# Graph attention: all 800 tiles of source rows gathered by GpSimd, none picked by TensorE

## The diff under test

The gather takes all four tiles of every quad (`picks` is empty), and everything that belongs to the picks is taken out of the attention: the source numbers spread over partitions, the comparisons, the multiplications, the evictions, the stores, the reloads and the features' store and load. The buffers `nodes`, `srcs` and `picked` go with them. Ring, blocks and the number that the ring holds back stay.

```diff
@@ gather_quads is unchanged; it takes all four tiles of a quad that is not in picks
-def pass_quads(sp, g, now, staged, rows_in, here, kept, step_done, held, picks, lead, fetch, fetched, fetching):
+def pass_quads(sp, g, now, staged, rows_in, here, kept, step_done, held, picks=(), lead=0, fetch=None, fetched=None, fetching=None):
...
         def _(pool):
-            gather_quads(pool, table, rows, now, held_up, staged, kept, rows_in, PICKED)
+            gather_quads(pool, table, rows, now, held_up, staged, kept, rows_in)
...
-            pass_quads(sp, g, now, staged, rows_in, here, kept, weighted, HELD, PICKED, 2, fetch, fetched, fetching)
-            sp.wait_ge(mixed, len(CUTS) * (PICKS + 1))
-            sp.dma_start(ft[:, :], g.features).then_inc(returned, 16)
-            sp.wait_ge(returned, 16)
+            pass_quads(sp, g, now, staged, rows_in, here, kept, weighted, HELD)
...
-            def store_picked(t, bank=mixture):
-                act.wait_ge(mixed, len(CUTS) * (t + 2))
-                if not (isinstance(t, int) and t == 0):
-                    act.wait_ge(stored, landed(t - 1, len(PIECES)))
-                act.copy(picked, bank).then_inc(evicted, 1)
-                act.wait_ge(evicted, t + 1)
-                wide(act, store[bass.ds(t, 1), :, :].rearrange("a p f -> (a p) f"), picked, stored)
...
-            def pick(t, r, bank=mixture):
-                pe.wait_ge(noded, len(CUTS) * t + r + 1)
-                if r == 0 and not (isinstance(t, int) and t == 0):
-                    pe.wait_ge(evicted, t)
-                for w in range(*CUTS[r]):
-                    ins = pe.matmul(bank, hot_n[:, w, :], xr[:, w, :], start=w == 0, stop=w == WIN - 1)
-                ins.then_inc(mixed, 1)
...
-                    if picking and q:
-                        pick(PER * b + i - IDLE + FIRST, q - 1)
                     spread_rows(k + 1, GROUP * b + i + (q + 1) // AHEAD, (q + 1) % AHEAD, places[q])
...
-            def point(t, i, r):
-                lo, hi = CUTS[r]
-                dve.wait_ge(mixed, len(CUTS) * t + r + 1)
-                src = wide_srcs.rearrange("p (t e) -> p t e", e=P)[:, bass.ds(i, 1), :].broadcast_to([P, hi - lo, P])
-                dve.tensor_tensor(hot_n[:, lo:hi, :], src, each(nodes[:, lo:hi], P), ALU.is_equal).then_inc(noded, 1)
...
-            for t in range(FIRST):
-                for r in range(len(CUTS)):
-                    point(t, t, r)
             for w in range(0, WIN, FIVE):
...
@@ attention_rows, ahead of each layer
-            sp.dma_start(g.features, ft[:, :]).then_inc(moved, 16)
...
-            sp.wait_ge(moved, 16 * (2 * len(PIECES) + 1))
+            sp.wait_ge(moved, 16 * 2 * len(PIECES))
```

More of the change, by code:

```diff
@@ L662, in attention @@
         zs, rest = (flat[:, 0:FIVE * f].rearrange("p (w f) -> p w f", f=f) for f in (D, ROW))
-        places = (BT * HEADS, 2 * HALF * HEADS, 2 * HALF * ACCW, ROW)
+        places = (BT * HEADS, 2 * HALF * HEADS, 2 * HALF * ACCW)
         ends_at = [sum(places[:n + 1]) for n in range(len(places))]
         assert ends_at[-1] <= 2 * PAD
-        logit, bent, values, picked = (g.both.bitcast(F32)[:, e - n:e] for n, e in zip(places, ends_at))
+        logit, bent, values = (g.both.bitcast(F32)[:, e - n:e] for n, e in zip(places, ends_at))
         logit = logit.rearrange("p (s h) -> p s h", h=HEADS)
@@ L669, in attention @@
         values = values.rearrange("p (a j f) -> p a j f", a=2, f=ACCW)
-        nodes = sc.sb("nodes", [P, WIN])
-        srcs = sc.sb("srcs", [P, GROUP * P], F16)
-        hot_n = ft[0:P, :].rearrange("p (w e) -> p w e", e=P)
         hot = sc.sb("hot", [P, AHEAD, HALF * P], BF16)
@@ L692, in attention @@
         turn = sc.ps("turn", [128, 2, 512])
-        mixture = turn[0:P, 1, 0:ROW]
-        late = sums[:, 1, 256:256 + ROW]
-        wide_srcs = turn[0:P, 0, 0:GROUP * P]
         held_up_too = sc.sem("held_up_too")
-        srcs_in, laid, noded, mixed, evicted, stored, fetching, returned = (sc.sem(x) for x in ("srcs_in", "laid", "noded", "mixed", "evicted", "stored", "fetching", "returned"))
-        fetched = [sc.sem(f"fetched{n}") for n in range(RING // PICK)]
-        store = g.picked_rows
         names = ("held_up", "warm", "own_ready", "step", "soft", "here", "kept", "spread", "reduced", "scaled", "summed")
@@ L742, in widen, with weigh @@
                 act.copy(values[:, q % 2, :, D:ACCW], tail[:, bass.ds(HALF * AHEAD * i + HALF * q, HALF), :]).then_inc(tailed, 1)
[L744 to L751, removed]
-            def store_picked(t, bank=mixture):
-                act.wait_ge(mixed, len(CUTS) * (t + 2))
-                if not (isinstance(t, int) and t == 0):
-                    act.wait_ge(stored, landed(t - 1, len(PIECES)))
-                act.copy(picked, bank).then_inc(evicted, 1)
-                act.wait_ge(evicted, t + 1)
-                wide(act, store[bass.ds(t, 1), :, :].rearrange("a p f -> (a p) f"), picked, stored)
-            def weigh(b, picking):
+            def weigh(b):
                 act.wait_ge(shifted, b + 1)
                 act.activation(weight[:, :, :], weight[:, :, :], ACT.Exp).then_inc(exped, 1)
-                if picking:
-                    store_picked(PER * b + PER - 1 + FIRST, late)
                 act.wait_ge(weights_turned, b + 1)
@@ L768, in weigh @@
                 act.wait_ge(soft, SOFT * b + SOFT)
-            load_srcs(0, FIRST)
             for q in range(2):
                 load_spread(q, q)
-            lay(0, FIRST)
-            act.wait_ge(laid, 1)
-            load_srcs(FIRST)
-            for t in range(FIRST):
[L777 to L780, removed]
             def spreads(i):
@@ L784, in spreads @@
                     load_spread(AHEAD * i + q + 2, (q + 2) % AHEAD)
[L786 to L789, removed]
+            with act.Fori(0, GROUP) as i:
                 spreads(i)
-                store_picked(i - IDLE + FIRST)
-            spreads(GROUP - 1)
             for q in range(2):
                 load_hot(q, q)
-            weigh(0, True)
+            weigh(0)
             def group(b, i):
@@ L802, in group @@
                     load_hot(c + 2, (q + 2) % AHEAD)
[L804 to L822, removed]
+            with act.Fori(1, BLOCKS) as b:
                 with act.Fori(0, GROUP) as i:
                     group(b, i)
-                weigh(b, False)
+                weigh(b)
             last = TEAMS - BSTEPS
@@ L837, in _ @@
                 act.wait_ge(hot_t_in[q], landed(TEAMS // AHEAD))
-            act.wait_ge(stored, landed(PICKS - 1, len(PIECES)))
-            act.wait_ge(srcs_in, landed(LAST + 1))
         @block.tensor
@@ L843, in _ @@
             begin(pe, spread, closed)
-            pe.sem_inc(mixed, len(CUTS))
             def spread_rows(k, m, q, source):
@@ L869, in sum_rows, with softmax @@
                 ins.then_inc(closed, 1)
-            def pick(t, r, bank=mixture):
-                pe.wait_ge(noded, len(CUTS) * t + r + 1)
-                if r == 0 and not (isinstance(t, int) and t == 0):
-                    pe.wait_ge(evicted, t)
-                for w in range(*CUTS[r]):
-                    ins = pe.matmul(bank, hot_n[:, w, :], xr[:, w, :], start=w == 0, stop=w == WIN - 1)
-                ins.then_inc(mixed, 1)
[L879 to L883, removed]
+            def softmax(b, more=True):
                 hold(pe, summed, after(BSTEPS * b + BSTEPS - 1), held_up_too)
@@ L887, in softmax @@
                 ins.then_inc(turned, 1)
-                if late_pick is not None:
-                    hold(pe, accd, after(BSTEPS * b - 1), held_up_too)
-                    pick(late_pick, 0, late)
                 hold(pe, ends_ready, b + 1, held_up_too)
@@ L898, in softmax @@
                 ins.then_inc(carry_turned, 1)
-                if late_pick is not None:
-                    for r in range(1, len(CUTS)):
-                        pick(late_pick, r, late)
                 places = step_places(nc, pe, g, BSTEPS * b + BSTEPS + 1) if more else None
@@ L907, in softmax, with four_steps @@
                 pe.matmul(sums[:, 0, 256:256 + HEADS], slot[:, :], delta[:, :], start=True, stop=True).then_inc(weights_turned, 1)
-                if late_pick is not None:
-                    hold(pe, evicted, late_pick + 1, held_up_too)
                 return places
-            def four_steps(b, i, places=None, picking=True):
+            def four_steps(b, i, places=None):
                 for q in range(AHEAD):
@@ L918, in four_steps @@
                         places = step_places(nc, pe, g, k + 1)
-                    if picking and q:
-                        pick(PER * b + i - IDLE + FIRST, q - 1)
                     spread_rows(k + 1, GROUP * b + i + (q + 1) // AHEAD, (q + 1) % AHEAD, places[q])
-            for t in range(FIRST):
-                for r in range(len(CUTS)):
-                    pick(t, r)
             pe.wait_ge(own_ready, 1)
             spread_rows(0, 0, 0, step_places(nc, pe, g, 0, 1)[0])
```

(52 more changed lines are left out.)

## What the kernel has to compute

```python
def _gatv2(h, src, dst, n, Wl, bl, Wr, br, att, bias):
    xl = (h @ Wl + bl).reshape(n, H, C)
    xr = (h @ Wr + br).reshape(n, H, C)
    x_i = xl[dst]
    x_j = xr[src]
    e = jax.nn.leaky_relu(x_i + x_j, NEG_SLOPE)
    logit = jnp.einsum('ehc,hc->eh', e, att)
    m = jax.ops.segment_max(logit, dst, num_segments=n)
    ex = jnp.exp(logit - m[dst])
    den = jax.ops.segment_sum(ex, dst, num_segments=n)
    alpha = ex / (den[dst] + 1e-16)
    out = jax.ops.segment_sum(alpha[..., None] * x_j, dst, num_segments=n)
    return out.reshape(n, H * C) + bias
...
for Wl, bl, Wr, br, att, bo, g, be in layers:          # three layers
    h_new = jax.nn.gelu(_layer_norm(_gatv2(h, src, dst, n, Wl, bl, Wr, br, att, bo), g, be), approximate=False)
    h = h + h_new if h.shape == h_new.shape else h_new
```

## Where the time went without the edit

| | |
|---|---|
| time, median of 3 runs | 6271.48 us (6266.55 to 6277.45) |
| the profiled execution: its time / its span | 6273.08 us / 6271.3 us |
| busy: PE, PEld, DVE, ACT, POOL | 77%, 68%, 66%, 24%, 59% of the span |
| mean DMA rate over the span | 102 GB/s |
| PE, picks into `turn` (L876 MATMUL, x5700) | 746.7 us busy, 288 ns each |
| DVE, one-hots of the picks (L968, x450) | 559.3 us busy, 1244 ns each |
| DMA issues `picked_rows<-both`, `rows<-picked_rows` | x150 each of 57.8 KB, x150 each of 6.7 KB |

### Profiler output for the unedited kernel

The page is one execution under the profiler, slowest core; times in us unless marked ns, Lnnn a source line. Parts: engine busy times, 40 slices in busy tenths (PEclk is TensorE's granted clock), DMA queues, the critical chain, the costliest instruction groups (busy, mean ns, idle before and its releaser), DMA issues. The chain is left out here.

```text
span 6271.3 us, 144041 instructions
## 1 busy us (share of the span) xinstructions
PE 4828.5 (77%) x38223; PEld 4237.5 (68%) x38224; DVE 4167.6 (66%) x8933; ACT 1523.2 (24%) x3777; POOL 3677.1 (59%) x3022
## 2 busy tenths in 40 slices
PE   7878884788888756888888568888886348988875
PEld 5765433688777756878877558887775337877764
DVE  8989125777777667777776577677775657655544
ACT  4764001011111120111111101111111104444443
POOL 0000001788777827878878457778785017777774
PEclk9999996899999978999999879999998679999996
DMA  6863441333333323333333233333333124444442
GB/s 165 221 182 126 126 126 37 82 100 97 96 100 98 97 82 79 98 97 102 103 99 101 79 76 101 97 99 99 99 102 91 30 55 117 119 114 114 113 109 68
DMA packets 697472, 642.34 MB, mean 102 GB/s; under 512 B 247063, under 2 KB 637612, under 8 KB 696540
## 3 DMA queue, kind: packets, MB, share of 16 engines
q0 software_dynamic: 240480, 224.74, 15.8%
q10 hardware_dynamic: 283209, 250.20, 13.6%
q1 hardware_dynamic: 173619, 165.34, 9.9%
HBM read 530.33 MB, written 106.38 MB: 102 GB/s over the span
## 5 line engine op out<-in xcount | busy, mean ns | idle before, releaser
L567 POOL DMA_INDIRECT rows<-row_table,now x2250 | 2794.6, 1242 | 1599.8 <-issue 1508.0
L567 POOL DMA_INDIRECT rows<-node_table,now x700 | 849.3, 1213 | 536.0 <-issue 531.5
L868 PEld LDWEIGHTS sums<-both,hot 125*125 125x125 f32 x5376 | 768.4, 200 | 248.7 <-issue 184.0
L868 PE MATMUL sums<-both,hot 125*125 125x137 f32 x5376 | 805.8, 296 | 167.6 <-DVE both L1014 124.7
L999 DVE SCALAR_TENSOR_TENSOR z<-zp,own 125x512 f32<-125x512 f32 x672 | 463.6, 690 | 660.3 <-PE zp L857 655.5
L857 PE MATMUL zp<-rows,ident 125*125 x2700 | 781.7, 414 | 60.6 <-SPq L592 60.1
L854 PE MATMUL zp<-parts,hot_t 125*125 x8100 | 628.9, 228 | 230.3 <-issue 181.5
L876 PE MATMUL turn<-xr,ft 125*125 125x132 f32 x5700 | 746.7, 288 | 68.5 <-DVE ft L968 67.1
L876 PEld LDWEIGHTS turn<-xr,ft 125*125 125x125 f32 x5700 | 722.5, 200 | 73.8 <-DVE ft L968 69.7
L854 PEld LDWEIGHTS zp<-parts,hot_t 125*125 125x125 bf16 x8100 | 588.4, 140 | 268.1 <-issue 265.6
L741 ACT CAST hot<-hot 125x500 f32<-125x500 bf16 x672 | 408.8, 608 | 1467.5 <-PE sums L868 728.4
(11 more groups left out here) (466 smaller groups left out, 5879.2 us busy)
## 6 DMA issues: line engine op xcount, KB each, us to landing
hot_t<-hots_t ACTq DMA_DIRECT2D x902, 122.1 KB
hot<-hots ACTq DMA_DIRECT2D x896, 122.1 KB
counts<-pairs SPq DMA_DIRECT2D x55, 685.1 KB
rows<-row_table,now POOLq DMA_INDIRECT x2250, 3.7
spread_slots<-slot_table POOLq DMA_DIRECT2D x56, 488.3 KB
hots_t<-hot_t SPq DMA_DIRECT2D x112, 218.8 KB
hots<-hot_dst SPq DMA_DIRECT2D x112, 218.8 KB
pairs<-cells SPq DMA_DIRECT2D x25, 685.1 KB
```

Source lines behind the costliest of these rows:

```text
L567: pool.indirect_dma_start(rows[:, q, j, :], None, table, bass.IndirectOffsetOnAxis(ap=now[:, n, lane + j:lane + j + 1], axis=0)).then_inc( ...
L868: ins = pe.matmul(sums[:, p, 0:ACCW], hot32[:, p, j * P:(j + 1) * P], values[:, p, j, :], start=j == 0, stop=j == HALF - 1)
```

## Forecast, written ahead of the run

GpSimd's issue of gathers bounds the attention: 800 gathers have a 1212 us floor, about 1226 us a layer with kept waits, 50 more; three layers add about 150 us, giving 6425 us (6375 to 6485).

## On the chip

Change in run time: +2.9%.

The changed kernel takes 6458.26 us (median of eight runs, 6448.67 to 6461.21) against 6273.24 us before on the same chips (eight runs, 6266.55 to 6279.34): 1.0292 times as long, with a 95% interval of 1.028 to 1.0303, or 185 us more. The profiled execution spans 6456.1 us, 184.8 us more than before.

A forecast was written before the change was run, and what follows sets the result against it.

The forecast's parts named there:

- What bounds the kernel: In the attention layers, GpSimd issues one gather every 1.52 us; less TensorE and VectorE work cannot bring rows in sooner.
- What the picks cost: In each layer's gathers, 42 us above 1136 undisturbed: start-up hole plus slower issues and ring-slot waits; 10 to 25 kept.
- the start-up hole: About 8 us without gathers in a layer's first window; should go, since the two opening picks leave the start.
- The term that was too small: Slower issues and ring-slot waits spread over a layer: 10 to 25 us kept above the 1212 us floor, giving about 1226.
- The step that failed: Gather pace in the attention: neighbours don't set it, since the node-table stage keeps the same, 1.518 us each.
- The remaining difference: Outside the layers' gathers: the 108 us between layers stay, as the features' store and reload lie beside other transfers.
- The strongest way to the other side: Attention gathers, slowed by VectorE or picks' transfers, would start every 1.30 us without them: near 5860 us; faster, chance 0.03.

## Looking back

### Why the prediction was right, and which term was too small

**What bounds the kernel: right.** The prediction held that GpSimd's issue of gathers sets the length of the three attention layers, one every 1.52 us, and that less work for TensorE and VectorE could not bring the rows in sooner. It forecast 6425 us (6375 to 6485), 150 us more. The time rose by 185 us, from 6273.24 to 6458.26 us (1.0292, interval 1.028 to 1.0303), and 174.8 of the profile's 184.8 us lie between the first and the last gather of the three layers. The main cause is the 150 additional gathers: with the kernel before changed only so that it gathers all 800 tiles, its picks still computed and stored, it took 1.0319 times as long as before, and with the picks taken out but only 750 tiles gathered, the fourth tile of every fourth quad left out of the sums, it took 0.9926 times as long. The difference between that and the changed kernel, some 230 us for 150 gathers, is 1.53 us each.

**What the picks cost: right in kind.** The prediction expected part of what the 750 gathers had lost to go with the picks, the start-up hole first of all. It went: a stop of 10.5 us in layer 1 (9.1 and 8.9 in the others) became none. The picks taken out alone were worth 47 us (36 to 57). That 230 us less 47 us make 183 us, close to the 185 measured, shows nothing, since both come from the same three times; the traces close the sum by themselves. At 1.515 us, 150 gathers are 227 us; the gaps between gathers lost the 47 us that they had beyond the usual 0.305 us each; and the long gathers' excess fell by 5 us. That leaves 175 us, and the layers' gathers took 174.8 us longer. So the 746.7 and 559.3 us of the picks' busy time lay beside the gathers, and what they cost came through the ring.

**The term that was too small.** The prediction took a layer's 1178 us, set them against 750 x 1.515 = 1136, took 8 us of the 42 us between them for the start-up hole, and kept 10 to 25 us of the rest, about 14 in the sum: 1226 us for a layer. The trace has 1235.6, 1233.8 and 1232.7 us, 8 us a layer more, 24 us over the three. The 42 us were two things, which the prediction did not take apart. About 15 us were waits for a free slot, and they went wholly. Over 20 us were gathers of up to 1.73 us in place of 1.21, and they stayed almost wholly (70.0 us in the three layers before, 64.8 after), because most of what lengthens them is not part of the picks: it is VectorE's multiply of rows by weights, which runs 224 times a layer in either kernel. With that multiply's weights read from PSUM in place of SBUF the kernel took 1.0200 times as long as before in place of 1.0292, about 58 us less, and the gathers over 1.25 us fell from 234 to 48. The picks' own comparisons, which have one input in PSUM, lengthened none: in the kernel before, 382 gathers started while one ran, and none took over 1.22 us.

**The step that failed.** The prediction said that neighbours do not set the pace, since the node-table stage keeps 1.518 us a gather. That holds for the 1.515 us of an undisturbed gather but not for the attention's mean of 1.543 us: there VectorE adds most of 1.8%. The mean of the line would have told it ahead of the run, 1242 ns in the attention against 1213 ns in the other stage, with the same median of 1212 ns. 29 ns more on 800 gathers are 23 us a layer, which the sum should have carried in full; it had 14.

**The remaining difference** of some 10 us, outside the gathers, where the prediction expected none, is spread over pieces of 1 to 5 us, and none was traced to the change.

**The strongest way to the other side**, a shorter pace once the picks' transfers and comparisons are gone, did not come: the pace between two undisturbed gathers is 1.515 us in both kernels.

**The lower clock: no cost seen.** TensorE's mean granted clock fell from 0.90 to 0.82 over the span, and to 0.74 in a window of the middle of layer 1, where it had been 0.91. With the picks running beside 800 gathers it was 0.94 in that window, and the kernel was still no faster. TensorE waits for landed rows at either clock, 202.5 us in that kernel and 557.5 us in the changed one, and in the changed one no gather waits for the ring beyond its usual gap.

The Trainium skill, in "SBUF — State Buffer", section "Who interferes with whom", says that a VectorE instruction with two SBUF inputs contends with a GpSimd instruction that reads SBUF, since its second input comes through the read interface that the two share. The runs agree: the gather's row numbers lie in SBUF, and the long gathers went from 234 to 48 when one input of the multiply moved to PSUM.

### What to carry to other kernels

Where one engine paces a stage, work that a busy engine takes over from it is worth its full pace per item, and costs only what it adds to the waits of the pacing engine, not its busy time: here a pick saved 1.53 us of gather and cost about 0.3 us (47 us for 150). To size a paced stage, take the median for the floor, and split what the mean has above it into waits (which go with their cause) and lengthened instructions (which stay as long as the neighbour that lengthens them does). For lengthened ones, lay the neighbour's timeline beside them: here the fix was one operand's place, at no cost to the instruction itself.

### What the runs showed of the hardware

An indirect gather of 125 rows of 528 bytes takes GpSimd 1.21 us and 0.30 us of gap, and so does one of 512 bytes a row from the node table. In the middle of a layer 40 start in 60 us with VectorE busy for 43.4 us of them or for 31.0. The 1.21 us hold as long as no VectorE operation on two SBUF inputs is running when it starts. If one is, the gather is held back: the one shown ended 1.08 us after the multiply, the others that were held 1.08 to 1.10 us after it, and the longest took 1.73 us. What is under way first goes first. Of 458 gathers over which such an operation began 0.2 us or more after their start, none took over 1.22 us. Where the two start within 0.04 us of each other the multiply gives way in place of the gather: it took up to 0.765 us in place of 0.682, and 30 of its 672 took over 0.70 us, all of them so. With one input in PSUM the multiply took at most 0.691 us (median 679 ns). VectorE's other large operation on the sums, which has one input in PSUM, and its reduction do not lengthen gathers: 309 started while the first ran alone and 243 while the second did, and none took over 1.22 us.
